# Two transformer layers on one core: attention ordered by chunk of queries, with the products between the layers as items inside it

**Profiler page.** How to read it: one execution, slowest core, us unless ns; L and a number is a source line. 1 busy time by engine, 2 the same in 40 slices (tenths; PEclk the granted TensorE clock), 3 DMA queues, 4 the chain that set the end, 5 groups by cost and what they waited for, 6 DMA issues and landing times.

```text
span 1104.1 us, 23428 instructions
## 1 busy us (share of the span) xinstructions
PE 965.3 (87%) x9312; PEld 388.1 (35%) x9312; DVE 788.6 (71%) x1082; ACT 709.4 (64%) x1368; POOL 155.0 (14%) x319
## 2 busy tenths in 40 slices
PE   6488898989889899896788998898898988999996
PEld 3122333333233334473222332333333344445544
DVE  7999898988989873347988889898898933301302
ACT  2145788888888887744346888788888877412210
POOL 2211002112111221222110121112002211000000
PEclk9658999999999999998569999999999999999998
DMA  5641101011010000007201010100100000000000
GB/s 198 221 164 49 31 21 34 16 31 38 4 43 24 16 2 3 1 1 234 75 1 30 17 38 16 31 24 16 34 25 26 3 2 1 1 1 1 19 1 20
DMA packets 38045, 41.70 MB, mean 38 GB/s; under 512 B 4272, under 2 KB 36272, under 8 KB 37808
## 3 DMA queue, kind: packets, MB, share of 16 engines
q1 hardware_dynamic: 36080, 32.79, 9.5%
q10 hardware_dynamic: 1856, 7.42, 1.8%
HBM read 26.16 MB, written 13.63 MB: 36 GB/s over the span
## 4 chain that ended last, share of the span: by engine, by line
PE 59%; DVE 29%; ACT 6%; issue 4%; DMA 1%; POOL 0%; POOLq 0%; SPq 0%; DVEq 0%; ACTq 0%
DVE maxp L1049 23%; PE OT L667 17%; PE MX L611 10%; PE ST L838 10%; PE ST L645 9%; ACT work L904 4%; PE MX L617 2%; PE MX L775 2%; PE MX L724 2%; PE ST L789 1%; ACT O L885 1%; PE ST L827 1%; PE ST L627 1%; PE ST L570 1%; PE MX L743 1%
## 5 line engine op out<-in xcount | busy, mean ns | idle before, releaser
L904 ACT ACTIVATE work<-ST 128x512 f32<-128x512 f32 (+1 forms) x1152 | 596.4, 574 | 171.3 <-PE ST L645 158.9
L1049 DVE TENSOR_REDUCE maxp<-MX 128x2 f32<-128x1024 f32 (+2 forms) x576 | 636.5, 1161 | 66.1 <-PE MX L617 46.2
L667 PE MATMUL OT<-work,Vq 128*32 128x256 f32 (+1 forms) x4608 | 360.8, 390 | 14.1 <-ACT O L885 12.9
L611 PE MATMUL MX<-Kn,Qn 48*128 48x512 bf16 (+3 forms) x768 | 145.9, 383 | 42.2 <-DVE maxp L1049 31.9
L667 PEld LDWEIGHTS OT<-work,Vq 128*32 128x32 f32 x4608 | 97.7, 110 | 167.3 <-issue 130.4
L645 PE MATMUL ST<-Qn,Kn 51*128 51x512 bf16 (+3 forms) x768 | 131.3, 359 | 4.6 <-ACT work L904 2.1
L611 PE MATMUL MX<-Kr,Qr 48*128 48x512 bf16 (+3 forms) x512 | 95.3, 375 | 19.7 <-DVE maxp L1049 18.5
L838 PE MATMUL ST<-work,W 128*128 128x512 f32 x256 | 110.2, 592 | 0.0
L611 PEld LDWEIGHTS MX<-Kn,Qn 48*128 48x128 bf16 x768 | 38.7, 96 | 171.9 <-DVE maxp L1049 100.8
L645 PE MATMUL ST<-Qr,Kr 51*128 51x512 bf16 (+3 forms) x512 | 90.5, 360 | 6.5 <-ACT work L904 2.0
L479 POOL TENSOR_TENSOR waited<-mhalf 128x4 f32<-128x4 f32 x96 | 19.0, 198 | 497.1 <-ACT work L904 497.1
(11 more groups left out here) (107 smaller groups left out, 657.3 us busy)
## 6 DMA issues: line engine op xcount, KB each, us to landing
Kr<-k_all SPq DMA_DIRECT2D x64, 96.0 KB, 2.3
Qn<-q_all SPq DMA_DIRECT2D x48, 96.0 KB, 2.3
Kn<-k_all SPq DMA_DIRECT2D x48, 96.0 KB, 2.4
W<-pack ACTq DMA_DIRECT2D x1, 3658.0 KB, 14.5
q_all<-O SPq DMA_DIRECT2D x8, 384.0 KB, 2.8
k_all<-O SPq DMA_DIRECT2D x8, 384.0 KB, 3.3
q_all<-O SPq DMA_DIRECT2D x8, 256.0 KB, 3.1
k_all<-O SPq DMA_DIRECT2D x8, 256.0 KB, 3.3
```

Of the source, the lines that this page charges most:

```text
L611: mm = pe.matmul(dst[h], Q[rows, a0 + x, at + i * P:at + (i + 1) * P], K[rows, a0 + x, k * CH:k * CH + width], start=True, stop=k < c)
L667: mm = pe.matmul(OT[32 * j:32 * j + 32, n0:n1], Vq[:, tile, j, :], probs[:, u % SLOTS, j, col + n0 - t0:col + n1 - t0], start=(tile == 0 a ...
L904: act.activation(probs[:, u % SLOTS, j, 0:WIDTH[u]], ST[:, n % RING, 0:WIDTH[u]], ACT.Exp).then_inc(s_exp, 1)
L1049: dve.reduce_max(maxp[:, c % 2, 4 * i:4 * i + 4, k].rearrange("p (a h) -> p h a", h=2) [:, :, a0:a0 + heads], MX[:, 2 * (n % 2):2 * (n % 2 ...
```

**Starting point.**

- time before, median of 3 runs (lowest to highest): 1103.49 us (1101.86 to 1103.61)
- profiled execution: time, span: 1105.85 us, 1104.1 us
- TensorE matmul, busy: 965.3 us (87%)
- VectorE, busy: 788.6 us (71%)
- ScalarE, busy: 709.4 us (64%)
- GpSimd, busy: 155.0 us (14%)
- chain that ended last, by engine: PE 59%, DVE 29%, ACT 6%, issue 4%

**Task.**

```python
def _L0_attn_ref(x, Wq, bq, Wk, bk, Wv, bv, Wo, bo):   # 16 heads of 8, 4 groups of keys and values
    q = (x @ Wq + bq).reshape(b, t, N_HEADS, D_HEAD).transpose(0, 2, 1, 3)
    k = (x @ Wk + bk).reshape(b, t, N_GROUPS, D_HEAD).transpose(0, 2, 1, 3)
    v = (x @ Wv + bv).reshape(b, t, N_GROUPS, D_HEAD).transpose(0, 2, 1, 3)
    k = jnp.repeat(k, HPG, axis=1)
    v = jnp.repeat(v, HPG, axis=1)
    q = _rope(q)
    k = _rope(k)
    scores = jnp.einsum('bhtd,bhsd->bhts', q, k) / scale
    scores = jnp.where(causal, scores, -jnp.inf)
    probs = jax.nn.softmax(scores, axis=-1)
    attn = jnp.einsum('bhts,bhsd->bhtd', probs, v)
    return attn.transpose(0, 2, 1, 3).reshape(b, t, N_HEADS * D_HEAD) @ Wo + bo

def _L0_ffn_ref(x, w1, b1, w2, b2):
    h = jax.nn.gelu(jnp.einsum('bse,eh->bsh', x, w1) + b1, approximate=False)
    return jnp.einsum('bsh,he->bse', h, w2) + b2

# _L1_attn_ref: the same causal attention, 16 heads with keys and values of their own, no rope, bias only bo

def _L1_ffn_ref(x, w1_w, w1_s, w2_w, w2_s, h1_w, h1_s, h2_w, h2_s, w3_w, w3_s):   # _tlin(x, w, s) = x @ w.T * s
    h = jax.nn.silu(_tlin(x, w1_w, w1_s)) * _tlin(x, w2_w, w2_s)
    h = jax.nn.gelu(_tlin(h, h1_w, h1_s), approximate=False)
    h = jax.nn.gelu(_tlin(h, h2_w, h2_s), approximate=False)
    return _tlin(h, w3_w, w3_s)

x = L0_attn_x                                  # (1, 2048, 128) float32; hidden width 512
x = _layernorm(x + _L0_attn_ref(x, ...))
x = _layernorm(x + _L0_ffn_ref(x, ...))
x = _layernorm(x + _L1_attn_ref(x, ...))
x = _layernorm(x + _L1_ffn_ref(x, ...))
```

**Change tried.** Both layers become one sequence of 32 phases in the order layer, chunk, quad, and of 288 steps. Maxima are made along one even path over all steps. The output product, the first layer's MLP, the second layer's projections and those of chunks 2 and 3 of the first become items, at most one to a step; an item writes the third score bank, which scores leave free around it. In a step with an item the sums of an earlier step run in one piece of 512 columns instead of two of 256. Queries of six phases and the keys of all quads stay in SBUF, values are read in place with 9 columns a head instead of a padded copy of 32. The split into bf16 parts, the arithmetic on the maxima and the normalisation beside the attention move to GpSimd. The MLP of the second layer stays behind the attention, with chunk 3's output product between its parts. The core of the diff:

```diff
+LEAD = 3
+LAG = 2
+SLOTS = 4
+QR = 6
+PHASES = [(L, c, g) for L in range(2) for c in range(NC) for g in range(QUADS)]
+NF = len(PHASES)
+def phase(L, c, g):
+    return NC * QUADS * L + QUADS * c + g
...
+def lay(chain, first, taken):
+
+    steps, at = [], first
+    for kind, L, c, i, gap in chain:
+        at += gap
+        while at in taken or at in ROWS_AT:
+            at += 1
+        taken.add(at)
+        steps.append((at, (kind, L, c, i)))
+        at += 1
+    return steps
+
+def project_chain(c):
+    return [(kind, 0, c, 0, 0) for kind in ("q", "qs", "k", "ks", "v")]
+
+def output_chain(L, c):
+    return [("turn", L, c, i, 0) for i in range(TPC)] + [("tattn", L, c, 0, 0), ("wo", L, c, 0, 0), ("chan", L, c, 0, 2)]
+
+def mlp_chain(c):
+    return [("w1", 0, c, m, 0) for m in range(KH)] + [("w2", 0, c, i, 0 if i else 3) for i in range(TPC)] + \
+        [("chan", 0, c, 1, 2)] + [(kind, 1, c, 0, 0) for kind in ("q", "k", "v")]
+
+def background():
+    taken, items = set(), []
+    for c in (2, 3):
+        items += lay(project_chain(c), 2, taken)
+    for c in range(NC):
+        items += lay(output_chain(0, c) + mlp_chain(c), max(START[phase(0, c, 3) + 1] + LAG + 1, items[-1][0] + 1), taken)
+    for c in range(NC - 1):
+        items += lay(output_chain(1, c), max(START[phase(1, c, 3) + 1] + LAG + 1, items[-1][0] + 1), taken)
+    return items
+
+ITEMS = background()
+ITEM = dict(ITEMS)
+AT = {what: t for t, what in ITEMS}
+GELU_AT = {AT["w1", 0, c, KH - 1] + 1: c for c in range(NC)}
...
+def bank_plan():
...
+    avoid = {}
+    for t, _ in ITEMS:
+        for h in (2 * t, 2 * t + 1, 2 * t + 2):
+            avoid[h] = True
+    for t, (kind, L, c, i) in ITEMS:
+        if kind == "w2" and i:
+            for h in range(2 * (AT["w2", L, c, i - 1]), 2 * t):
+                avoid[h] = True
+
+    def take(what, clear):
+        b = [x for x in order if x != 2 or not clear][0]
+        order.remove(b)
+        order.append(b)
+        use[what] = len(use)
+        bank[what] = b
+        held[what] = last[b]
+        last[b] = ("use", use[what])
+
...
+TAIL = [("gate", 0), ("turn", 0), ("turn", 1), ("gate", 1), ("turn", 2), ("turn", 3), ("h1", 0), ("tattn", 0), ("wo", 0),
+        ("h1", 1), ("chan", 0), ("h2", 0), ("h2", 1), ("out", 0), ("gate", 2), ("out", 1), ("gate", 3), ("h1", 2),
+        ("h1", 3), ("h2", 2), ("h2", 3), ("out", 2), ("out", 3)]
...
+        def spare(what):
+
+            if what in LAST_CHAIN:
+                return OT[:, :] if LAST_CHAIN.index(what) % 2 else MX[:, 3, :]
+            return ST[:, 2, :]
...
+            def normalise(kind, L, c):
+                ln = LN[kind, L, c]
+                powers(ln)
+                pool.wait_ge(s_rs, ln + 1)
+                for i in range(TPC):
+                    ins = pool.tensor_scalar(X[:, TPC * c + i, :], Y[:, ln % 2, i, :], mean_var[:, ln % 2, i, 0:1],
+                                             rstd[:, ln % 2, i:i + 1], ALU.subtract, ALU.mult)
+                ins.then_inc(s_ln, 1)
...
+            def split(part, n):
+
+                both = U[:, n % 2, :, :]
+                if part == "one":
+                    if n < NC:
+                        pool.wait_ge(s_u, 2 * n + 2)
+                    else:
+                        pool.wait_ge(s_bgr, TENANT["k", 1, n - NC, 0] + 1)
+                    pool.wait_ge(s_pst[n % 2], 96 * (n // 2))
+                    pool.tensor_copy(parts[:, n % 2, :, 0, :], both).then_inc(s_one, 2)
+                elif part == "rest":
+                    pool.wait_ge(s_one, 2 * n + 2)
+                    pool.tensor_tensor(both, both, parts[:, n % 2, :, 0, :], ALU.subtract).then_inc(s_r, 2)
+                elif part == "two":
+                    pool.wait_ge(s_r, 2 * n + 2)
+                    pool.tensor_copy(parts[:, n % 2, :, 1, :], both).then_inc(s_two, 2)
+                else:
+                    pool.wait_ge(s_two, 2 * n + 2)
+                    pool.tensor_tensor(parts[:, n % 2, :, 2, :], both, parts[:, n % 2, :, 1, :], ALU.subtract)\
+                        .then_inc(s_three, 2)
...
+            def item(kind, L, c, i):
+                what = (kind, L, c, i)
+                if L == 0 and kind in ("qs", "ks"):
+                    add_turned(c, 0 if kind == "qs" else 1, s_bgr, TENANT[what] + 1)
+                elif kind == "turn" and i == 0:
+                    add_bias("wo", L, c, "bo1" if L else "bo")
+                elif kind == "wo":
+                    normalise("wo", L, c)
                     if L == 0:
...
+            def item(what):
+
+                kind, L, c, i = what
+                bank = spare(what)
+                if kind != "w2" or i == 0:
+                    if what in HELD:
+                        let_go(what)
+                    if TENANT[what]:
+                        pe.wait_ge(s_bgr, TENANT[what])
+                xt = XT[:, c * CH:(c + 1) * CH]
+                if kind in ("q", "qs", "k", "ks"):
+                    if L:
+                        pe.wait_ge(s_scaled, 2)
+                    else:
+                        pe.wait_ge(s_xin2, 16)
+                    mm = pe.matmul(bank, w("W" + kind + ("1" if L else "")), xt, start=True, stop=True)
+                elif kind == "v":
+                    for t in range(TPC):
+                        mm = pe.matmul(bank[:, t * P:(t + 1) * P], xt[:, t * P:(t + 1) * P], w("Wv1" if L else "Wv"),
+                                       start=True, stop=True)
+                elif kind == "turn":
+                    pe.wait_ge(s_oe, phase(L, c, 3) + 1)
+                    for g in range(QUADS):
+                        mm = pe.transpose(bank[:, g * P:(g + 1) * P], O[:, (NC * L + c) % 2, g, i * P:(i + 1) * P], w("ident"))
+                elif kind == "tattn":
+                    for t in range(TPC):
+                        mm = pe.transpose(bank[:, t * P:(t + 1) * P], attn[:, t, :], w("ident"))
+                elif kind == "wo":
                     pe.wait_ge(s_rest, 16)
...
+            def step(t):
+
+                for n in range(PATH[2 * t], PATH[2 * t + 1]):
+                    max_pair(n)
+                scores(t, 0)
+                if t in ROWS_AT:
+                    max_rows(ROWS_AT[t])
+                if t in ITEM:
+                    item(ITEM[t])
+                elif t >= LAG:
+                    sums(t - LAG, 0)
+                for n in range(PATH[2 * t + 1], PATH[2 * t + 2]):
+                    max_pair(n)
+                scores(t, 1)
+                if t >= LAG:
+                    sums(t - LAG, None if t in ITEM else 1)
...
+            def exps(t, a):
+                for j in (2 * a, 2 * a + 1):
+                    act.wait_ge(s_st, USE[t, j] + 1)
+                    if t >= SLOTS:
+                        act.wait_ge(s_pv, t - SLOTS + 1)
+                    act.activation(probs[:, t % SLOTS, j, 0:WIDTH[t]], ST[:, BANK[t, j], 0:WIDTH[t]],
+                                   ACT.Exp).then_inc(s_exp, 1)
...
+            def gelu(c):
+                act.wait_ge(s_bgr, TENANT["w1", 0, c, KH - 1] + 1)
+                act.activation(hid0[:, :, :], hid0[:, :, :], ACT.Gelu).then_inc(s_gelu, 1)
...
```

More of the change, by code:

```diff
@@ L118 @@
[L118 to L131, removed]
@@ L134 @@
[L134 to L156, removed]
@@ L159 @@
-USE = bank_uses()
-NUSE = len(USE)
[L163 to L174, removed]
+TOPS = [len([c for _, c, _ in PHASES[:f + 1] if c]) for f in range(NF)]
@@ new lines, with tenancies @@
+ITEMS = background()
+ITEM = dict(ITEMS)
+AT = {what: t for t, what in ITEMS}
+GELU_AT = {AT["w1", 0, c, KH - 1] + 1: c for c in range(NC)}
+LAST_CHAIN = [("turn", 1, 3, i) for i in range(TPC)] + [("tattn", 1, 3, 0), ("wo", 1, 3, 0), ("chan", 1, 3, 0)]
+def tenancies():
+    of, n = {}, 0
+    for what in [what for _, what in ITEMS] + LAST_CHAIN:
+        of[what] = n
+        if what[0] != "w2" or what[3] == TPC - 1:
+            n += 1
+    return of
+TENANT = tenancies()
+LN = {}
+for _, (kind, L, c, i) in ITEMS:
+    if kind == "wo" or kind == "w2" and i == 0:
+        LN[kind, L, c] = len(LN)
@@ new lines, with load_step @@
+LN["wo", 1, 3] = len(LN)
+for c in range(NC):
+    LN["out", 1, c] = len(LN)
+SPLIT_AT, STORE_AT = {}, {}
+for n in range(2, 2 * NC):
+    end = AT[("ks", 0, n, 0) if n < NC else ("k", 1, n - NC, 0)]
+    for k, part in enumerate(("one", "rest", "two", "three")):
+        SPLIT_AT.setdefault(end + 1 + k, []).append((part, n))
+    STORE_AT[end + 6] = n
+def load_step(f):
+    if f < QR:
+        return 0
+    L, c, g = PHASES[f]
+    n = NC * L + c
+    at = max([START[f - QR + 1]] + [t + 1 for t, m in STORE_AT.items() if m == n])
+    return max(at, START[phase(0, 3, g)] + TPC) if L and c == 0 else at
@@ new lines, with max_path @@
+LOAD_AT = [load_step(f) for f in range(NF)]
+def max_path():
+    due = [(2 * (START[f] - LEAD), MAX_END[f]) for f in range(2, NF)]
+    may = [(2 * (LOAD_AT[f] + 2) if f >= QR else 0, MAX_END[f]) for f in range(NF)]
```

(233 more changed lines are left out.)

1127 lines of the change are left out of this document (375 added, 752 removed).

**After the run.** Faster: a run takes 0.6% less time than it did.

The changed kernel takes 1096.27 us (median of 11 runs, 1091.84 to 1100.72), the kernel before 1102.74 us beside it: a ratio of 0.994, 95% interval 0.9917 to 0.9962. It is faster, by 0.6% where 4.8% was forecast, and outside the range.

A forecast was written before the change was run, and what follows sets the result against it. No engine was taken as full: TensorE, VectorE and ScalarE wait on each other over three score banks. 1103 - 90 - 20 - 5 + 60 = 1048, say 1050 us, range 1015 to 1085.

The forecast's parts named there:

- saved between the layers: Stretch between the two layers, with few exponentials while VectorE reduces maxima: the change removes it, saving 90 us.
- saved at the start: Start of the run: two chunks instead of four projected ahead and fewer loads in front, an estimated 20 us saved.
- saved at the end: After the last exponential: the second MLP still runs there, with one chunk's output product beside it, 5 us saved.
- back in the attention: Cost of the 107 items placed in the 288 attention steps: 60 us added.
- 60 us, with four Gelus and their table loads in that: Items in the attention steps: 0.55 us each, 60 us in all, with four Gelus and their table loads included.
- The 0.55 us an item: Attention steps with an item: each of the 107 items counted as costing 0.55 us, 60 us in all.
- a product of 0.9 us: TensorE in an item step: one 128x512 f32 product takes about 0.9 us, a turn less.
- 0.3 us of slack a step: TensorE in each attention step: some 0.3 us of slack.
- The 2.7 us that I compared with: Attention step before the change: ScalarE's floor of 2.30 us, at its share of 0.82, makes about 2.7 us.
- The way to the slower side: Item steps: two banks serialise scores and exponentials, masks queue; 1.3 us an item, 140 us, kernel about 1128; slower 0.07.
- The queue on GpSimd that I feared: GpSimd, in the slower case: masks queue behind the splits and normalisations moved there, part of 1.3 us an item.

**Why the prediction was wrong.**

The main cause of the small gain: the stage between the layers did vanish, but what was gained came back inside the attention. Of 92 us saved before and between the layers, attention took 85.0 back (792.7 us before, 877.7 after). Two things make most of it. The 107 steps with an item have two score banks instead of three: with two banks forced on every step, steps without an item went from 2.41 to 3.28 us, the time of a step with one. And four Gelus stand in the exponentials' stream: with the Gelu left out the kernel took 1068.0 us, 28.3 less.

**The direction was right, and so was where the gain lies.** In the terms of the prediction's sum, with 2.75 us as the mean of the 288 steps before:

| us | forecast | measured |
|---|---|---|
| saved between the layers | 90 | 78.7 |
| saved at the start | 20 | 12.9 |
| saved at the end | 5 | 1.8 |
| back in the attention | 60 | 85.0 |
| of this: 107 item steps, 353.9 us, above the mean before | 60 | 59.4 |
| of this: the four steps with a Gelu, 28.2 us | inside the 60 | 17.2 |
| of this: the other 177 steps, 495.7 us | 0 | 8.5 |

So the savings were put 22 us too high and the cost 25 too low. Part of what I had counted as the middle was attention already: the 42 exponentials between 480 and 580 us all come after 534.4 us, in the second layer's first quad, and the first quad of each layer took 115 and 117 us, where the others took 92 to 96. Why the start gave 12.9 us and not 20 no run tests.

**"60 us, with four Gelus and their table loads in that" is the step that failed.** The item steps alone used up the 60 us, and nothing was left for the Gelus. Each stops the exponentials for 4.5 us, two table loads of 1.28 us and 1.91 us of work; with all score banks full TensorE stands for about 4 us, and half clock follows. In the kernel before, the Gelus of all four chunks stood together between the layers, with one table load at 464.16 us and one at 522.21, where no exponential waited for them. With the Gelu left out the attention took 848.5 us, 55.8 more than before, and the kernel's 1068.0 us lie inside the range of 1015 to 1085. The 28.3 us that this run saved are more than the 17.2 of the four steps themselves, because steps behind each stall ran at half clock: the 257 steps at full clock in both traces took the same time within 0.1 us in all.

**The 0.55 us an item was right as a number, partly by luck, and wrong as a mechanism.** I had made it of TensorE's work: a product of 0.9 us, a turn less, of which 0.3 us of slack a step would hide a part. But a turn (the four transposes of a tile of the attention's output), 0.59 us on TensorE, makes a step just as long as an MLP product of 1.1 us: 3.28 us both. The 2.7 us that I compared with is a mean (2.30 us over ScalarE's share of 0.82 is 2.8, a slip; the trace has 2.75), and it holds slow steps that carry no item now, such as those that turn the negated maxima into a row, 3.03 us in the median before. A full step, of 512 columns, that no item touches now runs at 2.41 us in the median, with the maxima spread evenly; in the kernel before it was 2.98 us in the first quad of a layer, 2.53 in the two middle ones and 2.73 in the last, beside the output product. Against 2.41 us an item costs 0.87 us. At the medians of untouched steps (2.41 us for 512 columns, 1.62 for 256) the 107 steps would have taken 244.4 us; they took 353.9, 109.5 more.

**The cause of the 3.28 us is the shared bank, with TensorE's own work close behind it.** With two banks forced on every step and nothing else changed, steps without an item went from 2.41 to 3.28 us and the kernel to 1233.76 us. With the MLP products cut to an eighth and a quarter, their steps stayed at 3.28 us. With a bank of the items' own, steps with a turn fell to 2.68 us, the sum of TensorE's pieces, but steps with an MLP product only to 3.17; with bank and cut together these took 2.70 at full clock. So neither limit can be lifted alone in the steps with a long product, and my 0.3 us of slack a step on TensorE, taken from its idle share in the kernel before, was no room for 1.1 us. The run with the items' own bank lost clock, so that it took only 10 us less than the change; from its steps at full clock I estimate that a free bank is worth about 38 us.

**The way to the slower side**, that scores and exponentials take turns on two banks at 1.3 us an item, was half right: they do, but an item step came to 3.28 us, 0.58 above the 2.7 that I started from, and not 1.3 above. The queue on GpSimd that I feared with it is small: TensorE waited 7.0 us in all for the masks there, in two places, and 4.7 us for the negated maxima.

**What to carry to other kernels.**

Work moved into a pipelined loop is paid for by the step it lands in, not by the average idle share: add up the engine's pieces of one step, and count the buffers that the step keeps. If the item borrows a buffer of the ring, measure the ring with one buffer less first, without any item; here that alone told the 3.28 us. A function of another table set placed among exponentials costs its loads both ways and what all engines behind it lose, here 28.3 us for four, so it needs a price of its own in the sum. The kernel before paid one load each way for all four chunks; whether they can be brought together in the new order was not tried.

**What the runs showed of the hardware.**

The granted clock did not follow TensorE's busy share. With the second head's products left out of the maxima and a free bank for the items, TensorE was busy 90% of the span instead of 88%, yet its mean clock was 0.916 instead of 0.952, the lower level (1.2 GHz) being granted in more and longer stretches: 126.4 us after the first 90 instead of 59.9. Part of the 90% is the lower level itself, at which matmuls last longer. With the MLP products cut as well it was 0.873, in a run of 1108.74 us. The run with two banks everywhere had 0.912 at 84% busy, the one without Gelu 0.968 at 89%. With the MLP products cut alone the clock stayed, 0.949. So a run that takes work off TensorE to show something else can lose time by the clock, and need not; compare its steps at full clock. What decides it these runs don't show.
